# A four-layer graph network on one core: ranking on three groups a step, types staged early, edge network of paired weights and bf16 message parts

## The chip, the cores and the metric

The kernel runs on one core of one Trainium2 chip. The metric is the time of one execution in microseconds (us) of the device. TensorE is called PE in the profile, VectorE DVE, ScalarE ACT, GpSimd POOL, and SyncE, which issues most transfers here, SP. All five run their own instruction streams and meet only in semaphores.

## The reference

Four graph layers run over the same edges, each followed by an add and a layernorm. There are 12,500 nodes of 64 features and 200,000 edges.

```
x = layernorm(x + sage(x, edges))            # two mean aggregations of h[src] by dst, 64x64 weights
x = layernorm(x + propagate(x, edges))       # 3 x: norm * x[dst] summed by src, add, l2 norm; mean of 4
x = layernorm(x + attention(x, edges, type)) # 2 hops: softmax over the edges of a source node
# the last one, whose inner loop is rewritten here
h = relu([x[dst], edge_attr] @ W1 + b1)      # 64 + 32 -> 64
m = relu(h @ W2 + b2)                        # 64 -> 64
x = layernorm(x + segment_sum(m, dst) / max(count, 1) + x)
```

## The kernel before

**Blocks, chunks, groups.** Nodes are cut into 98 blocks of 128 (`KB`). Edges of one pair of blocks are put four by four (`C = 4`) into chunks, 128 chunks make a group, and there are 544 groups (`NG`), all edges of a group having one common block at one end. So a gather of node rows is a product of a one-hot matrix with that block's rows, and a scatter-add is a product with a one-hot of the other sort.

**Unrolled loops.** Every pass is a block in which each engine runs its own `schedule(engine, n, unroll, lead, extra, step)`: the first `unroll` steps are written out, then a loop of `unroll` steps a turn, then the rest. `step(t, u, turn)` has a running number `t` and `u = t mod unroll`. `block_of` (L885) loads the block numbers of the next 1 or 8 groups from the table `tblk` into registers (TENSOR_LOAD in the order of instructions).

**Ranking (L390 to L558), 392 steps of 512 edges.** Each edge gets its place in the sorted order. PE turns one-hots over (L503) and spreads keys (L513), counts pairs of blocks in a running 98x98 table in PSUM (L525) and looks the running count up (L528); ACT copies the table to SBUF between two pairs of columns (`snapshot`, L467), DVE compares keys (L435), picks the count (L440, L442) and adds (L443, L446), POOL issues four indirect scatters a step (L555). DVE builds the one-hots (L424) of step t+1, then works on step t to its end.

**Expansion (L902 to L971), five passes of 544 groups.** PE spreads a row of places over 128 partitions (`spread`, L891) into one of two PSUM banks, DVE makes a one-hot of it (L941), PE multiplies it with the block's rows held as three bf16 parts of 64 (L928, 4 products of 192 columns), ACT evicts (L951) and SP stores 2 groups at a time (L964). With `keep` (the first and the third pass) SP also stores the one-hots (L961). PE spreads group t+1 ahead of the products of group t.

**Expansion of the attention layer (`expand_attention`, L1162 to L1256), two passes of 544 groups.** ACT and POOL widen stored one-hots to f32 in turns (`widen`, L1172; ACT the even groups, two ahead; POOL the odd ones), PE multiplies (L1191), ACT evicts in two pieces (L1210, L1213), DVE picks each edge's type with four SCALAR_TENSOR_TENSOR (L1229). At u = 0 of 8 groups ACT first waits for all of DVE's picks so far and then copies the types of the next 8 groups (L1202) into the one buffer `relf_x[0]`; in the same step, behind it, it widens group t+2.

**Edge network (`edge_mlp_pass`, L1577 to L1690), 544 groups.** For group t PE turns the edge attributes over (`turn_over`, L1649, 4 f32 transposes), makes the hidden layer in PSUM (L1660: three bf16 products of 512 columns; L1663: one f32 product of 512 columns with `w3b`), the messages (L1674: four f32 products of 64 columns with `w3c`, whose 65th row is the bias) and the sum by head (L1683: four f32 products of 64 columns). ACT evicts three times (L1621, L1626 with relu, L1635 with relu), DVE makes a one-hot (L1600) and adds to `acc` (L1611). An f32 product is two MATMUL instructions here, a transpose one.

## Time and profile before

| | |
|---|---|
| median of 3 runs | 18231.95 us (18223.07 to 18246.58) |
| the profiled execution | 18205.87 us, span 18204.1 us |
| busy, share of the span | PE 70%, DVE 66%, ACT 37%, POOL 33% |
| mean granted PE clock | 0.743 of full speed |

| stage | from, to (us) | steps |
|---|---|---|
| ranking | 566 to 2950 | 392 |
| expansions of layers 1 and 2 (one-hots) | 3843 to 4527, 5344 to 5921, 6772 to 7460, 8252 to 8848, 9644 to 10240 | 5 x 544 |
| expansions of layer 3 (products) | 11154 to 11744, 13472 to 14062 | 2 x 544 |
| edge network | 15872 to 18134 | 544 |

Shares of busy time are means over stages with different limits, so each stage is read by itself: the time of a step is the length of a stretch divided by the steps in it, and the wait that comes back in every step says what sets it. An idle time is given with the engine whose work ended it ("<-").

### The profile page before, as it was taken

To read this page: it belongs to the slowest core of one execution; us is meant where nothing else is said; L and a number is where in the kernel's file an instruction comes from. 1 tells how busy PE (TensorE), PEld (TensorE's weight loads), DVE (VectorE), ACT (ScalarE), POOL (GpSimd) and SP (SyncE) were. 2 spreads that over 40 slices of the span, in tenths; PEclk is the share of its full clock that TensorE was granted. 3 is DMA by queue.
4 is the path that set the end of the run, shared out by engine and by line. 5 is a ranking of instruction groups with operands and counts; after the bars stand their busy time and mean duration, and the time that the engine had idled before them with its cause. 6 is when DMAs were issued, how large, how long until landed. Compare 5 with 4: busy or idle time off the path is not lost. (4 is left out here: it accounts for less than half of the span.)

```text
span 18204.1 us, 364394 instructions
## 1 busy us (share of the span) xinstructions
PE 12661.2 (70%) x82800; PEld 9431.9 (52%) x82801; DVE 12053.0 (66%) x53426; ACT 6678.4 (37%) x15897; POOL 6097.3 (33%) x6481
## 2 busy tenths in 40 slices
PE   2666665347657547646656656888877888699998
PEld 2555554324543334333333335777767777466665
DVE  6766665445876875787787787888878888622222
ACT  0122221035027016206305303666656666333333
POOL 0466666700730740460470371233312333100000
PEclk9655555566569566657657757999989999799999
DMA  4000002376554556664564564633347333211111
GB/s 182 18 23 23 23 23 72 117 238 252 154 121 185 156 114 257 196 144 153 164 149 147 165 152 138 215 94 94 92 121 228 95 94 92 49 51 48 50 49 45
DMA packets 1294207, 2178.25 MB, mean 120 GB/s; under 512 B 170128, under 2 KB 944976, under 8 KB 1293520
## 3 DMA queue, kind: packets, MB, share of 16 engines
q1 hardware_dynamic: 999888, 1423.12, 23.0%
q0 software_dynamic: 293888, 751.22, 16.9%
q14 instruction: 386, 3.16, 0.1%
q8 instruction: 45, 0.74, 0.0%
HBM read 1193.57 MB, written 980.15 MB: 119 GB/s over the span
## 5 line engine op out<-in xcount | busy, mean ns | idle before, releaser
L994 POOL DMA_INDIRECT work<-msg,gidx x2720 | 2621.5, 964 | 4646.6 <-ACT gidx L983 3913.5
L1060 PE MATMUL ps<-work,za 128*128 128x192 bf16 x10880 | 1847.7, 348 | 1771.0 <-DVE za L1012 1068.7
L941 DVE TENSOR_SCALAR work<-ps,iota_p 128x512 bf16<-128x512 f32 x2720 | 1991.3, 749 | 1159.0 <-PE ps L891 1146.3
L951 ACT CAST work<-ps 128x768 bf16<-128x768 f32 x2720 | 2108.3, 800 | 1215.3 <-PE ps L928 1192.5
L1060 PEld LDWEIGHTS ps<-work,za 128*128 128x128 bf16 x10880 | 1292.4, 132 | 2168.3 <-DVE za L1012 1176.8
L928 PE MATMUL ps<-za,work 128*128 x10880 | 1755.2, 298 | 682.0 <-DVE work L941 652.1
L1012 DVE TENSOR_SCALAR za<-iota,za 128x128 bf16<-128x128 bf16 x10880 | 2143.6, 286 | 25.2 <-ACT za L986 25.2
L928 PEld LDWEIGHTS ps<-za,work 128*128 128x128 bf16 x10880 | 1016.5, 115 | 1721.2 <-issue 1672.6
L555 POOL DMA_INDIRECT rec_a<-work x1568 | 1579.1, 1007 | 826.3 <-DVE work L446 439.0
L1308 POOL DMA_INDIRECT work<-msg,gidx x1088 | 1028.1, 945 | 2109.6 <-ACT gidx L1318 1842.2
L1600 DVE TENSOR_TENSOR za<-iota,loc_b 128x512 f32<-128x512 bf16 x544 | 376.3, 692 | 1775.2 <-PE ps L1683 1774.7
L1424 DVE SCALAR_TENSOR_TENSOR work<-work,ps 128x96 f32<-128x96 f32 x4352 | 1106.5, 310 | 552.2 <-issue 264.7
L1028 DVE TENSOR_REDUCE work<-ps 128x64 f32<-128x192 f32 x2720 | 956.5, 352 | 570.8 <-PE ps L1060 464.5
L1387 PE MATMUL ps<-work,za 128*128 128x65 f32 x8704 | 1232.8, 288 | 26.0 <-ACT za L1335 3.1
L1387 PEld LDWEIGHTS ps<-work,za 128*128 128x128 f32 x8704 | 1133.3, 203 | 173.4 <-ACT za L1335 150.9
L1191 PE MATMUL ps<-za,work 128*128 x8704 | 1014.3, 277 | 189.1 <-ACT work L1172 189.0
L1229 DVE SCALAR_TENSOR_TENSOR work<-iota_n,work 128x32 f32<-128x32 f32 x4352 | 969.5, 288 | 223.1 <-ACT work L1213 219.0
L1191 PEld LDWEIGHTS ps<-za,work 128*128 128x128 f32 x8704 | 989.7, 193 | 213.7 <-issue 211.3
L891 PE MATMUL ps<-rows_b,ident 68*128 68x512 bf16 x1632 | 797.8, 489 | 233.7 <-PEq L174 217.2
L1335 ACT COPY za<-ps 128x512 f32<-128x512 f32 x1088 | 636.7, 585 | 864.7 <-PE ps L1377 863.3
L528 PE MATMUL ps<-work 98*128 98x98 f32 x3136 | 892.5, 440 | 0.0
L1346 ACT ACTIVATE za<-za,work 128x512 f32<-128x512 f32 x1088 | 778.3, 715 | 235.8 <-DVE work L1468 235.8
(264 smaller groups left out, 23875.8 us busy)
## 6 DMA issues: line engine op xcount, KB each, us to landing
msg<-work SPq DMA_DIRECT2D x1360, 384.0 KB, 2.4
work<-oh_kept_b SPq DMA_DIRECT2D x408, 512.0 KB, 3.9
msg<-work SPq DMA_DIRECT2D x544, 264.0 KB, 2.8
za<-oh_kept_a SPq DMA_DIRECT2D x272, 512.0 KB, 3.9
oh_kept_a<-work SPq DMA_DIRECT2D x272, 256.0 KB, 2.5
oh_kept_b<-work SPq DMA_DIRECT2D x272, 256.0 KB, 2.5
work<-msg,gidx POOLq DMA_INDIRECT x3808
rec_a<-nodes SPq DMA_DIRECT2D x68, 576.0 KB, 16.4
```

The source lines that it names most:

```text
L555: pool.indirect_dma_start(rec_a[:, :], bass.IndirectOffsetOnAxis(nidx[f][:, k:k + 1], 0), stage[f][:, k * RW:(k + 1) * RW], None).then_inc ...
L928: last = nc.tensor.matmul(to, oht(u)[:, j * P:(j + 1) * P], T3[:, bass.ds(blk[0][u], 1), :], start=True, stop=True)
L941: nc.vector.tensor_scalar(oht(u), ps[u % 2], iota_p[:], None, ALU.is_equal).then_inc(q["oht"], 1)
L951: nc.scalar.copy(EV[u // 2][:, (u % 2) * C * W3:(u % 2 + 1) * C * W3].rearrange("p (h w) -> p h w", h=2), ps2[1 + u % 2][:].rearrange("p ( ...
L994: pool.indirect_dma_start(M[u][:, k * C * W3:(k + 1) * C * W3], None, msg3[:, :], bass.IndirectOffsetOnAxis(gidx[u][:, k:k + 1], 0)).then_ ...
L1012: last = nc.vector.tensor_scalar(S[u % 4][:, j * P:(j + 1) * P], iota16[:, :], locf[u // 4][:, k:k + 1], None, ALU.is_equal)
L1060: last = nc.tensor.matmul(ps[4 + u % 4][:, 0:W3], S[u % 4][:, j * P:(j + 1) * P], m[:, j * W3:(j + 1) * W3], start=(j == 0), stop=(j == C ...
L1191: last = nc.tensor.matmul(ps[2 + u % 4][:, j * 98:(j + 1) * 98], OHT_x[u % 4][:, j * P:(j + 1) * P], T98[:, bass.ds(blk[0][u], 1), :], sta ...
L1229: nc.vector.scalar_tensor_tensor(out=junk_x[u % 2][:, j * REL:(j + 1) * REL], in0=iota_n[:, 0:REL], scalar=relf_x[0][:, u * C + j:u * C + ...
L1308: pool.indirect_dma_start(Ma[u][:, k * C * WA:(k + 1) * C * WA], None, msg[WA][:, :], bass.IndirectOffsetOnAxis(gidx[u][:, k:k + 1], 0)).t ...
L1387: last = nc.tensor.matmul(ps[6 + u % 2][:, 0:D + 1], SW[u % 2][:, j * P:(j + 1) * P], m[:, j * WA:j * WA + D + 1], start=(j == 0), stop=(j ...
L1424: nc.vector.scalar_tensor_tensor(out=junk_a[u % 2][:, j * 3 * REL:(j + 1) * 3 * REL], in0=iota3, scalar=relf_a[u // 8][:, (u % 8) * C + j: ...
```

## The change

It has four parts, and the rest of the program (gathers, sort of the second order, layernorms, the second attention pass) is as it was.

1. Ranking: one-hots have four buffers and are made two steps ahead; DVE's step compares for group t, picks for group t-1, builds one-hots for t+2, and finishes t-1; `eq` has four buffers, so the four comparisons don't wait for one another; `snapshot` waits for the counting products alone (new semaphore `cn`).
2. Expansion of layers 1 and 2: four row banks instead of two (ps0, ps1, ps6, ps7), `spread` three groups ahead.
3. Expansion of layer 3: two buffers of types; ACT copies those of the next 8 groups four groups ahead, and waits only for picks 8 groups old.
4. Edge network, rewritten: POOL packs the attributes of 8 groups; one transpose of 128x128 a group; `w3b` and `w3c` stand in blocks on a diagonal, so that a 128-row product does two or four edges of a chunk; biases are bf16 products of 3 rows; ACT copies the group's table rows to `own_u` (so PE reads no registers); messages are cut into three bf16 parts (ACT high and middle, DVE rest and low), and the sum by head is four bf16 products of 192 columns, reduced by DVE. `rouse` issues products that nobody reads: 24 at the start, and 8 at every 16th group.

```diff
@@ ranking
+        eq = [lay.take(2 * P) for _ in range(C)]
+        hs4, hd4 = ([a[f // 2][:, (f % 2) * C * KB:(f % 2 + 1) * C * KB] for f in range(4)] for a in (hs, hd))
...
                 def snapshot(t, m):
-                    act.wait_ge(q_r["mm"], 2 * t + m)
+                    act.wait_ge(q_r["cn"], 2 * t + m)
@@ expansion of layers 1 and 2
+            row_bank = [ps[0], ps[1], ps[6], ps[7]]
...
                     def spread(t, u, turn):
-                        need(pe, q["oht"], b0 + t - 1)
-                        row_to_all(o, ps[u % 2], u, turn).then_inc(q["row"], 1)
+                        if there(t - 4, NG):
+                            pe.wait_ge(q["oht"], b0 + t - 3)
+                        row_to_all(o, row_bank[u % 4], u, turn).then_inc(q["row"], 1)
                     def step(t, u, turn):
-                        if there(t + 1, NG):
-                            spread(t + 1, (u + 1) % 8, turn + (u + 1) // 8)
+                        if there(t + 3, NG):
+                            spread(t + 3, (u + 3) % 8, turn + (u + 3) // 8)
@@ expansion of layer 3, ScalarE
-                        if u == 0:
-                            need(act, q["q"], C * (b0 + t))
-                            nc.scalar.copy(relf_x[0], rel[o][:, bass.ds(t * C, 8 * C)]).then_inc(q["rf"], 1)
+                    def types(t, f):
+                        if there(t - 16, NG):
+                            act.wait_ge(q["q"], C * (b0 + t - 8))
+                        nc.scalar.copy(relf_x[f], rel[o][:, bass.ds(t * C, 8 * C)]).then_inc(q["rf"], 1)
...
+                        if u == 4 and there(t + 4, NG):
+                            types(t + 4, 1 - u16 // 8)
@@ edge network, TensorE
+                    def rouse(bank, n):
+
+                        for _ in range(n):
+                            nc.tensor.matmul(bank, ident16[:], U3[:, 0:8, 0:D], start=True, stop=True)
...
+                        if u == 0:
+                            rouse(ps[u % 2], 24 if static(t) and t == 0 else 8)
+                        nc.tensor.transpose(ps[u % 2][:, 0:P], attr[u // 8][:, (u % 8) * P:(u % 8 + 1) * P], ident[:]
+                                            ).then_inc(q["et"], 1)
...
+                        nc.tensor.matmul(ps[2 + u % 2][:, 0:2 * P], b1[:, 0:P], ones3[:], start=True, stop=False)
+                        for h in range(2):
+                            nc.tensor.matmul(ps[2 + u % 2][:, h * P:(h + 1) * P], wts["w3b"][:, h * P:(h + 1) * P],
+                                             eaT[u % 4], start=False, stop=False)
...
+                        for s in range(2):
+                            for j in range(3):
+                                last = nc.tensor.matmul(ps[2 + u % 2][s * D:(s + 1) * D, 0:2 * P],
+                                                        own_u[u % 4][:, j * D:(j + 1) * D], e[:, s],
+                                                        start=False, stop=(j == 2))
...
+                    def step(t, u, turn):
                         if there(t + 1, NG):
+                            turn_over(t + 1, (u + 1) % 16, turn + (u + 1) // 16)
+                        if there(t - 1, NG):
+                            messages(t - 1, u + 15)
                         if there(t, NG):
+                            hidden(t, u, turn)
+                        if there(t - 4, NG):
+                            by_head(t - 4, u + 12)
```

The other engines of the edge network, a step each: ACT does `table(t)` (128x192 bf16), `turned(t)` (128x128 f32), `hidden(t-1)` (relu, 128x256 f32), `high_part(t-2)` (relu, 128x256 to bf16), `middle_part(t-3)` (128x256 to bf16). DVE does `rest(t+4)` (SCALAR_TENSOR_TENSOR, 128x256), a reduction of 128x192, the one-hot of t+4 (128x512, now bf16), `low_part(t+3)` (128x256) and `add(t)` (128x64). Block numbers are loaded for 8 groups at a time by ACT and DVE.

**DVE in the ranking.** These are DVE's rows of one step before (s_r_own is DVE's own chain, s_r_mm PE's look-up, s_r_k the spread keys).

```order
L424 TENSOR_TENSOR za<-iota,nodes 128x392 [waits s_r_mm,s_r_t]
L424 TENSOR_TENSOR za<-iota,nodes 128x392
L435 SCALAR_TENSOR_TENSOR work<-ps,work,za 128x128 [waits s_r_k]
L435 SCALAR_TENSOR_TENSOR work<-ps,work,za 128x256 [waits s_r_own]
L435 SCALAR_TENSOR_TENSOR work<-ps,work,za 128x128 [waits s_r_own]
L435 SCALAR_TENSOR_TENSOR work<-ps,work,za 128x256 [waits s_r_own]
L440 TENSOR_TENSOR work<-ps,za 128x392 [waits s_r_own,s_r_mm]
L442 TENSOR_REDUCE work<-work 128x4 [waits s_r_own]
L443 TENSOR_TENSOR work<-work 128x4 [waits s_r_own]
L446 TENSOR_TENSOR work<-work,nodes 128x4 [waits s_r_own]
```

And these are the rows of one step of the changed kernel.

```order
L437 SCALAR_TENSOR_TENSOR work<-ps,work,za 128x128 [waits s_r_k,s_r_own]
L437 SCALAR_TENSOR_TENSOR work<-ps,work,za 128x256
L437 SCALAR_TENSOR_TENSOR work<-ps,work,za 128x128
L437 SCALAR_TENSOR_TENSOR work<-ps,work,za 128x256
L443 TENSOR_TENSOR work<-ps,za 128x392 [waits s_r_mm]
L448 TENSOR_TENSOR work<-work,nodes 128x4 [waits s_r_own]
L452 TENSOR_REDUCE work<-work 128x4 [waits s_r_own]
L425 TENSOR_TENSOR za<-iota,nodes 128x392 [waits s_r_mm,s_r_t]
L425 TENSOR_TENSOR za<-iota,nodes 128x392
L459 TENSOR_TENSOR work<-work 128x4 [waits s_r_own]
```

The work is the same; the one-hots (L424, now L425) have moved behind the pick, and the wait for PE's look-up (s_r_mm, now at L443) is for the step before.

**PE at the start of an expansion pass.** Before, one row more than its products need is spread (rows_a is the table of places, s_e_oht DVE's one-hots, s_e_ev ACT's evictions).

```order
L891 MATMUL ps<-rows_a,ident 128x512 x2
L885 TENSOR_LOAD tblk
L928 ISA [waits s_e_oht]
L928 MATMUL ps<-za,work 128x192 x4
L891 MATMUL ps<-rows_a,ident 128x512 [waits s_e_oht]
```

In the changed kernel:

```order
L905 MATMUL ps<-rows_a,ident 128x512 x4
L899 TENSOR_LOAD tblk
L944 ISA [waits s_e_oht]
L944 MATMUL ps<-za,work 128x192 x4
L905 MATMUL ps<-rows_a,ident 128x512 [waits s_e_oht]
```

Two more rows stand ahead of the load of block numbers; the load itself stays right ahead of the products at every 8th group.

**PE in one group of the edge network.** Before (s_m_hc, s_m_mc, s_m_ec are ACT's three evictions, s_m_oh DVE's one-hot):

```order
L1663 MATMUL ps<-work,w_w3b 64x512
L1674 MATMUL ps<-w_w3c,work 128x64 [waits s_m_mc,s_m_hc]
L1674 MATMUL ps<-w_w3c,work 128x64 x3
L1683 MATMUL ps<-work,za 128x64 [waits s_m_oh,s_m_mc]
L1683 MATMUL ps<-work,za 128x64 x3
L1649 MATMUL ps<-ident,za 32x128 [waits s_m_ec]
L1649 MATMUL ps<-ident,za 32x128 x3
L885 TENSOR_LOAD tblk
L1660 ISA [waits s_m_hc,s_m_ec,s_ml1]
L1660 MATMUL ps<-work,nodes 64x512
```

Two more pairs of L1660, like the last two rows, follow before the next L1663. In the changed kernel one group is:

```order
L1754 MATMUL ps<-ident,za 128x128 [waits s_m_ec]
L1783 MATMUL ps<-work,ones 128x256 [waits s_m_rest,s_m_hc]
L1785 MATMUL ps<-w_w3c,work 128x128 x2
L1765 MATMUL ps<-ones,work 128x256 [waits s_m_hc,s_m_u,s_m_ec]
L1767 MATMUL ps<-work,w_w3b 128x128 x2
L1773 MATMUL ps<-work 64x256 x6
L1795 MATMUL ps<-work,za 128x192 [waits s_m_sum,s_m_oh,s_m_lo]
L1795 MATMUL ps<-work,za 128x192 x3
```

There is no load of block numbers on PE any more, the products by head (L1795) are for the group four back, and each wait is for work that another engine began at least a PE block earlier.

## Rows read from the trace of the kernel before

**Rows 1.** Stretch of the ranking: busy PE, PEld, DVE, ACT, POOL; PE clock; DMA.

```profile
966.00:1366.00 400.00, 276.23 (x1316) 217.25 (x1315) 270.35 (x924) 89.92 (x396) 265.45 (x264) 0.50 0.09 23
```

**Rows 2.** Timeline, ranking: start, us, engine, line, [idle before <-releaser].

```profile
1499.79 0.57 DVE L440 TENSOR_TENSOR work<-ps,za 128x392 f32<-128x392 f32 x1 [1.28 <-PE ps L528]
...
1502.38 1.17 POOL L555 DMA_INDIRECT rec_a<-work  x1 [0.97 <-DVE work L446]
```

**Rows 3.** Timeline of POOL, first steps of the ranking.

```profile
573.78 1.13 POOL L555 DMA_INDIRECT rec_a<-work  x1 [27.77 <-DVE work L446]
...
577.75 0.95 POOL L555 DMA_INDIRECT rec_a<-work  x1 [0.30 <-issue]
579.18 0.98 POOL L555 DMA_INDIRECT rec_a<-work  x1 [0.47 <-issue]
```

**Rows 4.** Line L941 by stretch, passes 1, 2 and 4: DVE busy (one-hots), clock, DMA.

```profile
3900.00:4500.00 600.00, 348.88 (x473) 0.68 0.69 258
5400.00:5900.00 500.00, 338.96 (x470) 0.90 0.50 185
...
8300.00:8840.00 540.00, 359.07 (x491) 0.83 0.48 178
```

**Rows 5.** Timeline, second expansion pass, at PE's load of block numbers.

```profile
5702.05 0.50 PE L928 MATMUL ps<-za,work 128*128 x4
...
5702.64 0.39 PE L891 MATMUL ps<-rows_a,ident 68*128 68x512 bf16 x1
...
5704.10 0.50 PE L928 MATMUL ps<-za,work 128*128 x4 [1.08 <-DVE work L941]
...
5704.44 0.38 PE L891 MATMUL ps<-rows_a,ident 68*128 68x512 bf16 x1
...
5704.74 1.50 ACT L951 CAST work<-ps 128x768 bf16<-128x768 f32 x2 [1.30 <-PE ps L928]
```

**Rows 6.** Timeline, first expansion pass (one-hots kept), the same place.

```profile
4306.36 0.39 PE L891 MATMUL ps<-rows_a,ident 68*128 68x512 bf16 x1
...
4308.34 0.82 PE L928 MATMUL ps<-za,work 128*128 x4 [1.60 <-DVE work L941]
...
4309.38 0.85 PE L928 MATMUL ps<-za,work 128*128 x4
```

**Rows 7.** Timeline, expansion of layer 3, where the types are copied.

```profile
11408.19 0.22 ACT L1202 CAST work<-rel_b 128x32 f32 x1 [1.57 <-DVE work L1229]
11409.16 7.38 PE L1191 MATMUL ps<-za,work 128*128 x64 [1.21 <-ACT work L1172]
11417.87 0.35 PE L1191 MATMUL ps<-za,work 128*128 x1 [1.33 <-ACT work L1172]
```

**Rows 8.** As rows 1: expansion of layer 3, then edge network.

```profile
11160.00:11740.00 580.00, 496.60 (x4281) 484.75 (x4281) 478.87 (x4275) 421.82 (x1406) 166.66 (x268) 1.00 0.78 245
...
16966.00:17966.00 1000.00, 1000.00 (x6060) 621.19 (x6059) 215.34 (x485) 374.81 (x727) 0.00 (x0) 1.00 0.17 50
```

**Rows 9.** Timeline of PE, one group of the edge network.

```profile
17003.87 0.83 PE L1660 MATMUL ps<-work,nodes 128*64 128x512 bf16 x3
17004.63 1.07 PE L1663 MATMUL ps<-work,w_w3b 32*64 32x512 f32 x2
17005.63 1.11 PE L1674 MATMUL ps<-w_w3c,work 65*128 65x64 f32 x8
17006.57 1.06 PE L1683 MATMUL ps<-work,za 128*128 128x64 f32 x8
17007.46 0.60 PE L1649 MATMUL ps<-ident,za 128*32 128x128 f32 x4
17007.99 0.83 PE L1660 MATMUL ps<-work,nodes 128*64 128x512 bf16 x3
```

**Rows 10.** Groups by line and form, edge network: count | busy us, mean ns | idle before.

```profile
L1600 DVE TENSOR_TENSOR za<-iota,loc_b 128x512 f32<-128x512 bf16 x243 | 168.2, 692 | 787.4 <-PE ps L1683 787.4
...
L1635 ACT ACTIVATE work<-ps 128x256 f32<-128x256 f32 x242 | 92.7, 383 | 107.7 <-PE ps L1674 107.7
```

More of the change, by code:

```diff
@@ L446, in step @@
-                    nc.vector.tensor_tensor(nidx[f][:, 0:C], found[h], padoff[:, bass.ds(t * C, C)],
-                                            ALU.add).then_inc(q_r["ix"], 1)
+                    h, f, p, g = u % 2, u % 4, (u + 1) % 2, (u + 3) % 4
+                    c.wait()
+                    if there(t, NQ):
+                        dve.wait_ge(q_r["k"], t + 1)
+                        for k in range(C):
+                            w = P * (1 + k % 2)
+                            row = ps[3 + h][:, (k + 1) * P - w:(k + 1) * P]
+                            c.inc(nc.vector.scalar_tensor_tensor(
+                                out=eq[k][:, 0:w], in0=row, scalar=own_key[f][:, k:k + 1], in1=mask2[:, 2 * P - w:2 * P],
+                                op0=ALU.is_equal, op1=ALU.mult, accum_out=inner[h][:, k:k + 1]))
@@ new lines, in step @@
+                    ranked = c.n
+                    if there(t - 1, NQ):
+                        dve.wait_ge(q_r["mm"], 2 * t)
+                        c.inc(nc.vector.tensor_tensor(look, ps[5 + p][:, 0:C * KB], hd4[g], ALU.mult))
+                    looked = c.n
+                    if there(t, NQ):
+                        c.wait_for(ranked)
+                        dve.sem_inc(q_r["kc"], 1)
+                        c.inc(nc.vector.tensor_tensor(base[h], inner[h], padoff[:, bass.ds(t * C, C)], ALU.add))
@@ new lines, in step @@
+                    if there(t - 1, NQ):
+                        c.wait_for(looked)
+                        dve.sem_inc(q_r["lk"], 1)
+                        c.inc(nc.vector.tensor_reduce(found[p], look.rearrange("p (g n) -> p g n", n=KB), AX, ALU.add))
+                    if there(t + 2, NQ):
+                        one_hots(t + 2, u + 2)
+                    if there(t - 1, NQ):
+                        c.wait()
+                        if there(t - 5, NQ):
+                            dve.wait_ge(s_sc[g], 64 * (turn + (u + 3) // 4 - 1))
+                        nc.vector.tensor_tensor(nidx[g][:, 0:C], found[p], base[p], ALU.add).then_inc(q_r["ix"], 1)
@@ L930, in step @@
                         last.then_inc(q["mm"], 1)
-                    spread(0, 0, 0)
-                    schedule(pe, NG, 8, 1, 0, step)
+                    for t in range(3):
+                        spread(t, t, 0)
+                    schedule(pe, NG, 8, 3, 0, step)
                 @block.vector
@@ L1616, in _, with table @@
+                    for t in range(-4, 0):
+                        step(t, t % 8, -1)
+                    schedule(dve, NG, 8, 4, 0, step)
                 @block.scalar
                 def _(act):
+                    blk = [None]
+                    def table(t, u):
+                        if u % 8 == 0:
+                            blk[0] = block_of(mybir.EngineType.Activation, o, t, 8)
+                        if there(t - 4, NG):
+                            act.wait_ge(q["h"], t - 3)
+                        nc.scalar.copy(own_u[u % 4].unsqueeze(1), U3[:, bass.ds(blk[0][u % 8], 1), :]).then_inc(q["u"], 1)
@@ new lines, in by_head @@
+                    def by_head(t, u):
+                        pe.wait_ge(q["lo"], t + 1)
+                        pe.wait_ge(q["oh"], t + 1)
+                        if there(t - 2, NG):
+                            pe.wait_ge(q["sum"], t - 1)
+                        for j in range(C):
+                            last = nc.tensor.matmul(ps[6 + u % 2][:, 0:W3], Sm[u % 4][:, j * P:(j + 1) * P],
+                                                    ME[u % 4][:, j, :], start=(j == 0), stop=(j == C - 1))
+                        last.then_inc(q["out"], 1)
@@ L1677, in step @@
-                        if there(t - 1, NG):
-                            v = (u + 1) % 2
-                            pe.wait_ge(q["mc"], t)
-                            pe.wait_ge(q["oh"], t)
-                            need(pe, q["acc"], t - 2)
-                            for j in range(C):
-                                last = nc.tensor.matmul(ps[6 + v][:, 0:D], Sm[(u + 3) % 4][:, j * P:(j + 1) * P],
-                                                        ME[v][:, j * D:(j + 1) * D], start=(j == 0), stop=(j == C - 1))
-                            last.then_inc(q["out"], 1)
+                            hidden(t, u, turn)
```

252 lines of the change are left out of this document (146 added, 106 removed).

## The prediction

> **What bounds the kernel now.** The page's shares hide that each pass has its own limit, so I cut the span into stages by the first and last start of their lines, read the busy time by engine for a stretch of each, then the timeline over a few steps, and looked for the wait that comes back in every step. Four stages are touched.
>
> *Ranking.* In 400 us POOL issues 264 scatters, four a step, so a step takes 6.06 us; PE is busy 4.19, DVE 4.10 and POOL 4.02 of it, none of them full [rows 1]. The timeline shows a ring: DVE stands 1.28 us before its pick (L440) because PE's look-up for the same group ends late, and POOL stands 0.97 us before each step's first scatter because DVE's last row (L446) comes after that pick [rows 2].
>
> *Expansions of layers 1 and 2.* Length over one-hots gives 1.27 us a group in the first pass, 1.06 in the second, 1.10 in the fourth [rows 4]; the third reads like the first (both keep one-hots), the fifth like the fourth. DVE needs 0.75 of that and ACT, back to back, 0.75. With two row banks, a row can be spread only behind the products of the group before, and those wait for DVE, which waits for a row. Once in 8 groups the load of block numbers comes on top: from the spread to the next products 1.46 us pass [rows 5], 1.98 where one-hots are kept [rows 6]. The reader should see there that the idle time is put down to DVE, whose one-hot was long ready: it is the load.
>
> *Expansion of layer 3.* PE does 64 instructions (8 groups) in 7.38 us without a gap, then stands 1.21 to 1.33 us; a round is 8.71 us [rows 7]. ACT stands 1.57 us for DVE's last pick, copies the types, and only then widens the group that PE waits for. PE's own table load shows no gap within the 64, as PE is behind its instruction stream there.
>
> *Edge network.* PE is busy 1000 of 1000 us at full clock, DVE 215, ACT 375 [rows 8]: PE alone sets 4.12 us a group [rows 9].
>
> **The change, part by part.** The sum is made against the profiled execution, 18205.87 us, which lies 26 below the median of the runs, 18231.95; the last line is on the scale of the median.
>
> *1. Ranking.* DVE's pick now is for the group before, so PE's look-up has a step of time, and PE no longer waits for a snapshot behind its own look-ups. DVE does as many instructions as before: 4.10 busy plus short waits, about 4.7. PE 4.2 to 4.4. So POOL is next: it issues four scatters and three waits a step. Unheld, three scatters took 3.97 us and the fourth with the next step's waits 1.43, that is 5.40 [rows 3]; this had a long first scatter (1.13, otherwise 0.95 to 0.98), without which it is 5.22. In mid-pass the first scatter also is long, 1.17 [rows 2], while DVE builds one-hots. I take 5.40, because the one-hots still run beside some scatter: (6.06 - 5.40) x 392 = 259 us. Bounds: 5.22 gives 329; 5.60, with some waits left, 180. The Trainium skill, SBUF — State Buffer, "Who interferes with whom", says that a tensor_tensor on DVE takes only the read side of the port pair shared with GpSimd and so should not hold up descriptor writing; by that rule 5.22 and 329 would be the sum, and the row's 1.17 against 0.96 speaks against relying on it.
>
> *2. Expansions.* Rows now lie ready for three groups, so DVE and PE no longer wait for each other. ACT is next. After PE starts the last products of a round, the spread comes 0.59 later, the next products 1.46 after it, and their eviction starts 0.64 after that: 2.69 us [rows 5]. ACT still has two evictions to do (1.50, the x2 row there), as it has two PSUM places, so it stands 1.19 us once in 8 groups: (8 x 0.75 + 1.19)/8 = 0.90 us a group at full clock. With 1.98 for 1.46 [rows 6] it is 0.96. At half clock PE is the limit: 1.04 us from products to products [rows 6]. If that ran unbroken, PE's stream is ahead and the table load is hidden (1.04 in all); if not, (8 x 1.04 + 1.19)/8 = 1.19, or 1.25 with one-hots kept. The granted clock says how much time is at which level (2.4 GHz being 1.00 and 1.2 GHz 0.50): 0.68, 0.90 and 0.83 [rows 4], so 36%, 80% and 66% at the high one. Weighing with today's shares gives 1.15, 0.96 and 1.00 if the load is exposed (294 us in all), 1.01, 0.93 and 0.95 if it is hidden (some 510). I take 1.09, 0.95 and 0.97: 2 x 0.18 + 0.11 + 2 x 0.13 = 0.73 a group, x 544 = 397 us. Bounds: full clock everywhere, 2 x 0.31 + 0.16 + 2 x 0.20 = 1.18, 642 us; half clock and exposed load, nothing gained. Transfers take 0.69 of their engines' time in a kept pass; at 1.09 us that is 0.80, about what layer 3 already runs at, 0.78 [rows 4, 8].
>
> *3. Types staged early.* ACT's wait is for picks 8 groups old, so it ends nothing. PE's floor is 7.38 a round [rows 7]. DVE is busy 0.83 and ACT 0.73 of 8.71, 7.2 and 6.3 us [rows 8], so DVE is close behind, and transfers would go from 0.78 to 0.88. I take 7.75: 0.96 x 136 rounds = 131 us. Bounds: 7.38 gives 181, no gain 0. Four more instructions cost nothing: ACT has 2 us to spare in a round.
>
> *4. Edge network.* PE's price per instruction from one group [rows 9]: three bf16 products of 512 in 0.76, so 0.13 for 256 columns; f32 with 64 columns 0.94/8 = 0.12 and 0.89/8 = 0.11; f32 transposes of 128 columns 0.53/4 = 0.13; f32 of 512 columns 0.50. The new group: transpose 0.13; eight bf16 products of 256 columns (six with the table, two biases) 0.90 to 1.01, the low end by the four products of 192 in 0.34 [rows 5]; four of 192 columns 0.34; four f32 products of 128, eight instructions, between 0.11 (64 columns) and 0.13 (128), 0.9 to 1.07; the unread products 8 x 0.25 in 16 groups, 0.13. Sum 2.4 to 2.7. The five ACT instructions: three of 256 at 0.38, two smaller, under 1.7 with the table load under 1.9. DVE: one-hot 0.69, and from its pace 0.35 for each of two 256-column steps, 0.3 for the reduction, 0.22 for the addition: 1.9 (0.69 and 0.38 stand in [rows 10]), with table loads and five waits 2.3. Both stay under PE, and stages lie a step or more apart, so PE sets 2.6 us: (4.12 - 2.6) x 544 = 827 us, less 10 for the first 24 unread products and the longer fill: 817. Bounds: 2.42 gives 925; 3.1, with hand-offs on the path, 555.
>
> Sum: 259 + 397 + 131 + 817 = 1604 us; 18206 - 1604 = 16602, on the median's scale 16,630 us.
>
> **Rivals.**
> *A, the expansions stay with a half-clocked PE.* Each round keeps a stop of PE for the table load (1.60 us idle in the kept pass [rows 6]), and after it the products read 0.82 instead of 0.50. If denser work doesn't lift the clock and the load stays exposed, the passes give 50 us instead of 397: 16,980. For it: the kept passes are at 0.68 now. Against: the second pass has nearly the same stop and holds 0.90 [rows 4]. The Trainium skill, TensorE: Matmul & The Clock Gate, "HAM oscillation — how this bites in real kernels", says that bursts parted by waits fall back to the low clock again and again; by it this rival would be the rule in all five passes, and the 0.90 of the second pass does not agree.
> *B, the edge network is held by hand-offs or DVE.* DVE's five instructions wait for four different signals of PE and ACT in one order; if a group takes 3.2 us, the part gives 500: 16,950. For it: DVE at 2.3 has 0.3 to spare. Against: everything is two or more steps ahead in the order.
> *C, staging types does nothing,* because PE's table load (1.46 with its spread [rows 5]) comes out where ACT's wait was: 16,760. Against: no gap shows within the 64 products.
> *D, everything meets its floor:* expansions 560, edge network 900, ranking 300: 16,340.
> *E, slower.* PE runs the edge network at half clock, since it now waits for others: 2.6 becomes 5.2, and with 0.5 us of waits 5.7 a group: 1.58 x 544 = 860 us lost against 787 won elsewhere: 18,305. It decides from 5.6 us a group up. Against: layer 3 holds clock 1.00 with PE busy 0.86 of the time [rows 8].
>
> **How the numbers follow.** Forecast 0.56, A 0.14, B 0.12, C 0.06, D 0.08, E 0.03, A and B together 0.01. The range reaches to A and B with some of their spread, and to D: 16,350 to 17,080. 0.2% (36 us) is about what a measurement of this kernel can tell from no change; only E ends slower, and between it and the others hardly anything: faster 0.96, same 0.01, slower 0.03.
>
> **What would show it.** Ranking: POOL's idle time before a step's first scatter gone, 5.4 us a step, DVE's wait for the look-up gone. Expansions: DVE no longer waits for rows; ACT stands about 1.2 us once in 8 groups; a wait of two evictions at PE. Layer 3: no ACT wait before the types, PE nearly full. Edge network: 2.6 us a group, PE full at clock 1.00. Wrong if ranking shows a new wait of POOL for DVE, if the clock in the expansions is under 0.7, or if the edge network's PE stands for DVE or ACT.

## The result, and the profile after

| | before | after |
|---|---|---|
| median | 18233.37 us (18223.07 to 18246.58, 4 runs) | 17124.4 us (17104.94 to 17136.54, 4 runs) |
| ratio, 95% interval | | 0.9393 (0.9381 to 0.9405) |
| profiled execution, span | 18205.87, 18204.1 us | 17117.83, 17115.6 us |

The change gains 1109 us (1088 between the profiled executions), where 1604 were forecast; 17,124 lies 44 us above the range. Each stage is measured below from the first to the last start of its main line, one execution each. The five rows add up to 1114 us; the rest of the program took 26 us longer in the second execution.

| stage | before | after | change | forecast |
|---|---|---|---|---|
| ranking | 2377 | 2035 | -342 | -259 |
| five expansions of layers 1 and 2 | 3141 | 2994 | -147 | -397 |
| two expansions of layer 3 | 1181 | 1166 | -15 | -131 |
| second attention pass, untouched | 1556 | 1653 | **+97** | 0 |
| edge network | 2242 | 1535 | -707 | -817 |

The stages by window, in the order ranking, passes 1, 2 and 4 of the expansions (columns as in [rows 1]):

```profile
966.00:1366.00 400.00, 305.15 (x1541) 255.36 (x1540) 276.91 (x1079) 105.11 (x462) 306.10 (x309) 0.50 0.10 27
3560.00:4080.00 520.00, 401.15 (x2346) 233.79 (x2344) 343.31 (x471) 362.84 (x470) 0.00 (x0) 0.81 0.80 296
4950.00:5450.00 500.00, 386.66 (x2340) 223.32 (x2339) 340.55 (x469) 360.14 (x468) 0.00 (x0) 0.84 0.50 184
7850.00:8350.00 500.00, 395.29 (x2299) 232.80 (x2297) 335.58 (x460) 357.40 (x460) 0.00 (x0) 0.80 0.49 180
```

*Ranking.* 309 scatters in 400 us are 5.18 us a step. POOL's timeline answers to [rows 2] and [rows 3]:

```profile
1504.70 0.95 POOL L568 DMA_INDIRECT rec_a<-work  x1 [0.31 <-issue]
1505.96 0.96 POOL L568 DMA_INDIRECT rec_a<-work  x1 [0.30 <-issue]
1507.22 0.96 POOL L568 DMA_INDIRECT rec_a<-work  x1 [0.30 <-issue]
1508.49 1.18 POOL L568 DMA_INDIRECT rec_a<-work  x1 [0.30 <-issue]
```

Starts are 1.26 us apart and nobody is waited for: POOL's own issuing is the bound. The 1.18 is a long scatter of the kind that [rows 2] has first in its step. It runs, as that one did, beside DVE's one-hots:

```profile
1507.80 1.03 DVE L425 TENSOR_TENSOR za<-iota,nodes 128x392 bf16<-128x392 bf16 x2
```

The releasers of the whole line POOL L568 say in sum what ended its idle time (us, times):

```profile
  issue: 476.5, 1563
  DVE work L459: 29.8, 3
```

*Expansions of layers 1 and 2.* A round of 8 groups in the second pass, where [rows 5] stood, PE first and then ACT:

```profile
5211.24 0.39 PE L905 MATMUL ps<-rows_a,ident 68*128 68x512 bf16 x1
5212.88 0.50 PE L944 MATMUL ps<-za,work 128*128 x4 [1.25 <-DVE work L958]
```

```profile
5213.51 6.25 ACT L968 CAST work<-ps 128x768 bf16<-128x768 f32 x8 [1.53 <-PE ps L944]
5221.37 2.42 ACT L968 CAST work<-ps 128x768 bf16<-128x768 f32 x3 [1.61 <-PE ps L944]
```

From the spread to the next products it is 1.64 us. ACT does 8 evictions back to back (0.78 each) and then stands: 7.86 us a round. DVE's one-hots are long ready, and the name in the bracket is only the last semaphore; what stands in PE's program there is the load of block numbers.

*Layer 3.* The row of the types (L1219) has no wait any more; the wait stands a few rows behind it, at the widening of one-hots, and PE stops at every fourth group instead of every eighth [rows 7]:

```profile
10908.38 0.25 ACT L1219 CAST work<-rel_b 128x32 f32 x1
...
10911.68 0.62 ACT L1189 CAST work<-work 128x512 f32<-128x512 bf16 x1 [1.23 <-DMA work<-oh_kept_b]
```

```profile
10903.49 3.81 PE L1208 MATMUL ps<-za,work 128*128 x32 [0.64 <-ACT work L1189]
10907.85 3.81 PE L1208 MATMUL ps<-za,work 128*128 x32 [0.55 <-ACT work L1189]
10912.58 3.81 PE L1208 MATMUL ps<-za,work 128*128 x32 [0.92 <-ACT work L1189]
```

Who waited for whom, in 540 us of that pass (total, times, longest):

```profile
POOL work L1189 <- DMA work<-oh_kept_b: 238.5, 81, 3.9
...
ACT work L1189 <- DMA work<-oh_kept_b: 97.7, 111, 1.7
```

*Second attention pass.* Its code is the same. Once in its 16-group turn DVE stands for nothing that the profile shows; after the change it stands twice, a few instructions apart:

```profile
14341.88 0.31 DVE L1448 SCALAR_TENSOR_TENSOR work<-work,ps 128x96 f32<-128x96 f32 x1 [5.11 <-issue]
...
14344.14 0.32 DVE L1448 SCALAR_TENSOR_TENSOR work<-work,ps 128x96 f32<-128x96 f32 x1 [1.70 <-issue]
```

In 1000 us of the pass this wait was 85.1 us, 21 times, before, and is

```profile
DVE work L1448 <- issue: 144.7, 42, 5.9
```

The DMA queue that the profile calls "instruction" tells more. In the same stretches of 1000 us it moved, before and after,

```profile
q14 instruction: 107, 0.88, 0.3%
q14 instruction: 122, 1.00, 0.3%
```

and in the whole pass 165 packets before and 196 after, that is one more in each of the 31 turns of the loop. In every one of the 31 turns before, such a packet starts 1.90 to 1.97 us ahead of the end of DVE's stop; after, one starts 2.02 to 2.10 us ahead of the end of the long stop, and one 1.7 to 2.2 us ahead of the end of the short one. So the stop reads as a wait for code, though the record doesn't say which engine's code a packet holds.

*Edge network.* One group on PE, to set beside [rows 9]:

```profile
16300.75 0.27 PE L1754 MATMUL ps<-ident,za 128*128 128x128 f32 x1
16300.97 0.28 PE L1783 MATMUL ps<-work,ones 3*128 3x256 bf16 x1
16301.17 0.71 PE L1785 MATMUL ps<-w_w3c,work 128*128 128x128 f32 x4
16301.82 0.28 PE L1765 MATMUL ps<-ones,work 3*128 3x256 bf16 x1
16302.03 0.71 PE L1767 MATMUL ps<-work,w_w3b 128*128 128x128 f32 x4
16302.67 0.53 PE L1773 MATMUL ps<-work 128*64 128x256 bf16 x6
16303.12 0.51 PE L1795 MATMUL ps<-work,za 128*128 128x192 bf16 x4
16303.47 0.27 PE L1754 MATMUL ps<-ident,za 128*128 128x128 f32 x1
```

```profile
15800.00:16800.00 1000.00, 997.27 (x7577) 680.45 (x7575) 626.15 (x1763) 488.76 (x1760) 47.24 (x44) 1.00 0.24 72
```

PE is full at clock 1.00, as in [rows 8], and a group takes 2.72 us, or 2.83 with its share of the unread products.

### The profile page after: what moved, and what is told of

Read it like the earlier page. It is cut to its first block and busy times, and to the rows that moved or that the text cites. A ratio compares the mean times of both kernels' runs of the same rounds, so it can differ in the third digit from the quotient of the medians.

```text
span 17115.6 us, 361104 instructions
## 1 busy us (share of the span) xinstructions
PE 11759.2 (69%) x80912; PEld 9128.9 (53%) x80913; DVE 12224.2 (71%) x55073; ACT 6594.9 (39%) x16986; POOL 6134.4 (36%) x6549
## 5 line engine op out<-in xcount | busy, mean ns | idle before, releaser
L944 PEld LDWEIGHTS ps<-za,work 128*128 128x128 bf16 x10880 | 1089.7, 115 | 1511.7 <-issue 1383.6
L568 POOL DMA_INDIRECT rec_a<-work x1568 | 1557.7, 993 | 506.9 <-issue 476.5
L1253 DVE SCALAR_TENSOR_TENSOR work<-iota_n,work 128x32 f32<-128x32 f32 x4352 | 850.9, 255 | 323.0 <-ACT work L1235 287.0
L437 DVE SCALAR_TENSOR_TENSOR work<-ps,work,za 128x128 f32<-128x128 f32 (+1 forms) x1568 | 561.4, 415 | 585.3 <-PE ps L524 585.2
```

The source lines that it names most:

```text
L568: pool.indirect_dma_start(rec_a[:, :], bass.IndirectOffsetOnAxis(nidx[f][:, k:k + 1], 0), stage[f][:, k * RW:(k + 1) * RW], None).then_inc ...
L944: last = nc.tensor.matmul(to, oht(u)[:, j * P:(j + 1) * P], T3[:, bass.ds(blk[0][u], 1), :], start=True, stop=True)
```

## The experiments

Ratios are to the kernel before, with 95% intervals.

| kernel | median, us | ratio |
|---|---|---|
| ranking alone | 17880.91 | 0.9812 (0.9796 to 0.9829) |
| expansions alone | 18047.71 | 0.9908 (0.9892 to 0.9925) |
| types alone | 18181.94 | 0.9977 (0.9967 to 0.9986) |
| edge network alone | 17527.44 | 0.9618 (0.9602 to 0.9634) |
| after, no unread products in the loop | 17022.19 | 0.9338 (0.9323 to 0.9354) |
| after, 5 memsets | 17000.33 | 0.9332 (0.9317 to 0.9348) |
| after, 64 memsets | 17020.88 | one run |
| after, 15 memsets | 16989.26 | one run |
| after, four load buffers | 16944.06 | 0.9295 (0.9280 to 0.9311) |
| the same, types part undone | 17124.84 | 0.9401 (0.9385 to 0.9416) |
| after, POOL copies table rows | 16305.76 | 0.8951 (0.8936 to 0.8966) |
| before, POOL copies table rows | 17478.86 | 0.9592 (0.9576 to 0.9608) |
| after, PE's stop filled | 16861.56 | 0.9252 (0.9237 to 0.9267) |
| four of these together | 16016.37 | 0.8787 (0.8773 to 0.8802) |

### Each part alone

Each kernel is the one before with the hunks of one part, for the ranking as an example:

```diff
-                    act.wait_ge(q_r["mm"], 2 * t + m)
+                    act.wait_ge(q_r["cn"], 2 * t + m)
...
+                    if there(t + 2, NQ):
+                        one_hots(t + 2, u + 2)
```

> The kernel before with the ranking part of the change alone. Theory (each part acts in its own stage, as the two traces read): the ranking takes 2035 us instead of 2377, 5.19 us a step, the rest is as before; 342 us faster, ratio 0.981. Rival (the forecast's size): POOL's first scatter of a step stays long beside DVE's one-hots, 5.40 us a step, 259 us, ratio 0.986. The second attention pass stays at 1565 us from first to last start: this part makes DVE's program five instructions shorter, which should not matter.

> The kernel before with the expansion part alone (four row banks, rows spread three groups ahead). Theory (the load of block numbers stops PE in every round of 8 groups whatever is spread ahead): the five passes fall from 3141 us together to about 2993, by 148 us, most of it in the first and the third, which keep one-hots; ratio 0.992. Rival (the forecast's size): 397 us, ratio 0.978. The granted clock in the second pass falls below the 0.90 of before if denser waiting is its cause, and stays 0.90 if the drop in the changed kernel came from elsewhere. The second attention pass stays at 1565 us, as DVE's program keeps its length.

> The kernel before with the types part alone. Theory (ACT's wait for the picks is replaced by a wait for the load of kept one-hots, and the longer DVE program of this part moves DVE's attention loop to a place where its code takes longer to arrive): the two expansions of layer 3 gain 14 us together, the second attention pass goes from 1565 to about 1660 us, so the kernel is about 80 us slower, ratio 1.0045. Rival 1 (the attention pass is slowed by another part, by the transfers or by the clock): 14 us faster, ratio 0.999. Rival 2 (forecast): 131 us faster, 0.993.

> The kernel before with the edge network part alone. Theory (own stage only): 2.84 us a group with the unread products, 713 us faster, ratio 0.961, and the second attention pass stays at 1565 us, since what is rewritten lies behind it in every program. Rival: part of the 97 us that the second attention pass lost comes from this part (other shapes of the weights in SBUF, more loads at the start): it reads 1600 us or more, ratio 0.963 or above.

Ranking 346 us by the medians, stage 2041: the floor is POOL's own. Expansions 179 us, stages 2976. Edge network 699 us, stage again 1535. Types 45 us faster, not slower: the layer-3 passes took 572.5 and 572.2 us (36 together), and the second attention pass stayed at 1556. So my theory that the longer DVE program of the types part slows that pass was wrong as put: in all four kernels it takes 1548 to 1556 us. The four gains sum to 1269 us, and together they give 1109; 97 of the missing 160 are that pass, which is slow in the combination only. Layer 3 explains some 25 more: 1166 us in the changed kernel's profiled execution is high, as six variants with the same code there took 1138 to 1146 us, so that its part is worth about 40 us in the combination too. The expansions also vary, 2976 to 3029 us in eight executions of the new code (the 2976 is the kernel with this part alone) and 3141 to 3163 in four of the old. The last 40 us are within that.

The granted clock of the second expansion pass was 0.82 to 0.83 in all four, so the 0.90 of [rows 4] was the exception; where the old code ran again (ranking, types and edge network alone), this pass took 594 to 595 us instead of 577.

### Where the code of DVE lies

```diff
         def l1_end(c):
+            for _ in range(5):
+                c.link(nc.vector.memset(scrap[:], 0.0))
```

> The changed kernel with five one-column memsets of an unused tile on DVE ahead of the layer-3 expansions. They put DVE's loop of the second attention pass at the instruction number that it has in the kernel with the types part alone, where the pass took 1556 us. Theory (where DVE's loop lies decides how its code arrives): the pass falls from 1653 to about 1555 us, the kernel is 97 us faster, ratio 0.994. Rival (it is the place of another engine's code, or of the whole program in memory, or chance): 1653 us again, ratio 1.000.

> The changed kernel with 64 one-column memsets of an unused tile on DVE ahead of the layer-3 expansions, instead of 5. Theory 1 (what counts is DVE's place within a stretch of 64 instructions): the second attention pass takes 1653 us again. Theory 2 (it counts within a longer stretch, or not by a fixed one): 1555 us.

> The changed kernel with 15 one-column memsets of an unused tile on DVE ahead of the layer-3 expansions. DVE's loop of the second attention pass then starts at the same instruction number as in the kernel whose table rows POOL copies, where the pass was slow (1654 us). Theory 1 (the number alone decides): 1650 us again. Theory 2 (other things of the program's layout count too): about 1555 us.

Five memsets of one column make the kernel 124 us faster, of which the second attention pass, now 1554 us, is 99; in the same 1000 us as above DVE's wait reads

```profile
DVE work L1451 <- issue: 90.0, 22, 4.8
```

With 64 memsets it takes 1550, but the first attention pass goes from 1553 to 1587, by a wait on another line (29.2 us in 1000, 21 times); with 15 it is 1549 and the first 1551. Where the expansions are those with POOL's copies, DVE has the same 15 instructions more ahead of that loop, and the pass took 1654. So what stands ahead of the loop decides, and DVE's place alone doesn't. It isn't chance either: the five variants of the changed kernel without memsets took 1650 to 1654 us in this pass, the three with them 1549 to 1554. The instruction queue parts them in the same way: the slow second passes, in the changed kernel and in those five, have 196 or 197 packets, and the fast ones 165 to 167 in every kernel. So the pass is slow where a turn needs one more transfer of code. Which layouts need it isn't known, and the 34 us of the first pass with 64 memsets come without one (166 packets).

### Two waits in one place: layer 3

```diff
-        OH_x = [lay.take(4 * C * P // 2).bitcast(BF16) for _ in range(2)]
+        OH_x = [lay.take(4 * C * P // 2).bitcast(BF16) for _ in range(2)]
+        OH_x += [ZA[:, k:k + 4 * C * P // 2].bitcast(BF16) for k in (NB * 98, NB * 98 + 4 * C * P // 2)]
...
-                        if there(t + 2, QG):
-                            load(t + 2, u)
+                        if there(t + 3, QG):
+                            load(t + 3, (u + 3) % 4)
```

> The changed kernel with four buffers for the kept one-hots of layer 3 instead of two (two more in the free end of the table's tile) and the load three quarters of a buffer turn ahead of its use instead of one and a fraction. Theory (after the types part the expansion waits for those loads): PE's stops before every fourth group go, a round of 8 groups takes PE's 7.4 to 7.8 us instead of 8.5, each pass falls from 583 to between 505 and 530 us, 110 to 150 us faster, ratio 0.992. Rival 1 (transfers are the bound, 0.84 of their engines' time already): passes stay at 575 to 585, ratio 0.999. Rival 2 (PE's own load of block numbers, 1.2 us once in 8 groups, comes out instead): 570 us a pass, ratio 0.998.

The passes take 499.8 and 502.5 us, 164 less than after the change, and PE runs without a gap:

```profile
10899.77 17.45 PE L1209 MATMUL ps<-za,work 128*128 x152
```

```profile
10730.00:11200.00 470.00, 468.31 (x4110) 463.17 (x4109) 432.48 (x4107) 394.55 (x1348) 158.22 (x257) 1.00 0.91 291
```

That is 7.35 us for 64, PE's floor, with transfers at 0.91: both rivals fall. The 152 products span at least two loads of block numbers, and neither shows as a gap. In this kernel I undid the types part:

```diff
-                        if u == 4 and there(t + 4, NG):
-                            types(t + 4, 1 - u16 // 8)
+                        if u == 0:
+                            need(act, q["q"], C * (b0 + t))
+                            nc.scalar.copy(relf_x[u16 // 8], rel[o][:, bass.ds(t * C, 8 * C)]).then_inc(q["rf"], 1)
```

> The changed kernel with four buffers for the kept one-hots, as before, but with the types part undone: ACT copies the types at the start of 8 groups and only after all of DVE's picks so far. Theory (two waits were in line for the same place, the types and the loads, and the change took away only the first): with the second one gone the first comes out again, PE stands about 1.2 us in 8 groups, a pass takes 575 to 590 us instead of 500, ratio to the kernel before 0.938. Rival (the types part was worth nothing, the loads alone were the limit): 500 to 515 us a pass, ratio 0.930.

Passes of 581.0 and 582.2 us; PE's old stop is back, with ACT's wait for the picks:

```profile
10906.23 7.38 PE L1209 MATMUL ps<-za,work 128*128 x64 [1.17 <-ACT work L1190]
```

```profile
10905.26 0.22 ACT L1226 CAST work<-rel_b 128x32 f32 x1 [1.40 <-DVE work L1254]
```

So either wait alone holds the pass at 570 to 590 us. The types part was worth 15 to 40 us by itself, and 161 (1163 - 1002) once the loads are early.

### The load of block numbers on PE

```diff
-                        if u == 0:
-                            blk[0] = block_of(mybir.EngineType.PE, o, t, 8)
+                        pe.wait_ge(q["own"], b0 + t + 1)
...
-                                                    T3[:, bass.ds(blk[0][u], 1), :], start=True, stop=True)
+                                                    own_t[u % 4], start=True, stop=True)
...
+                        if u == 0:
+                            blk[0] = block_of(mybir.EngineType.Pool, o, t, 8)
+                        if there(t - 4, NG):
+                            pool_wait(pool, q["mm"], b0 + t - 3)
+                        nc.gpsimd.tensor_copy(own_t[u % 4].unsqueeze(1), T3[:, bass.ds(blk[0][u], 1), :]
+                                              ).then_inc(q["own"], 1)
```

> The changed kernel with the expansions of layers 1 and 2 rid of the load of block numbers on PE: POOL, idle there, loads them and copies each group's table rows (128 x 192) to one of four small buffers, which PE reads. Theory (that load stops PE, and with it ACT and DVE, once in 8 groups): the stop of 1.6 us goes, a round at full clock takes 8 x 0.78 = 6.3 us instead of 7.9, and the five passes fall from 2994 us to 2500 or less, at least 400 us faster, ratio 0.975. Rival 1 (the half-granted clock is the limit): the clock falls further without stops, passes stay above 0.98 us a group, 2670 us or more, gain under 330. Rival 2 (POOL's copies hold up DVE's one-hots at their shared port): DVE's 0.75 us one-hot becomes 0.9 or longer and the gain is under 200 us.

> The kernel before with one edit: in the expansions of layers 1 and 2 POOL loads the block numbers and copies the table rows for PE. The two row banks and the spread one group ahead stay as they were. Theory (PE's load was the whole limit; four row banks matter little without it, since PE is no longer late): the five passes fall from about 3150 us to 2500 or less, ratio 0.965 or below, clock near 1.00 in them. Rival (both are needed: with two banks DVE waits for a row that is spread behind the products that wait for DVE, 0.75 + 0.38 us and two hand-offs): passes stay at 0.95 us a group or more, 2600 us or more, ratio 0.970 or above.

819 us faster than the changed kernel by the medians. The five passes take 2210 us. First a kept pass (one that also stores its one-hots), then one without, and ACT in it:

```profile
3560.00:3960.00 400.00, 312.92 (x2261) 171.30 (x2259) 318.52 (x453) 338.98 (x452) 152.05 (x452) 1.00 1.01 371
4850.00:5200.00 350.00, 320.40 (x2288) 171.47 (x2288) 327.44 (x459) 338.17 (x459) 153.17 (x458) 1.00 0.69 257
```

```profile
5002.45 5.91 ACT L979 CAST work<-ps 128x768 bf16<-128x768 f32 x8 [0.21 <-PE ps L942]
5008.56 1.50 ACT L979 CAST work<-ps 128x768 bf16<-128x768 f32 x2 [0.21 <-PE ps L942]
```

Kept passes run at 0.88 us a group with their transfers full (1.01), the others at 0.76 to 0.77 with ACT nearly full. Both rivals fall: the clock is 1.00, and POOL's copies leave the one-hot at 749 ns:

```profile
L969 DVE TENSOR_SCALAR work<-ps,iota_p 128x512 bf16<-128x512 f32 x459 | 328.4, 749 | 22.6 <-PE ps L906 12.5
...
L958 POOL COPY work<-za 128x192 bf16 x458 | 153.4, 347 | 196.9 <-PE ps L942 196.9
```

With two row banks (the kernel before plus POOL's copies) the passes take 2411 us, 0.88 to 0.90 us a group. So most of the gain doesn't need the four banks, but they are worth 200 us on top, more than the 165 that they give alone. The edit also gives PE fixed addresses for its rows; what that is worth by itself isn't measured, but the stop came once in 8 groups, where the load stands, and not in every group.

The third kernel leaves the load where it is and only fills PE's stop:

```diff
+                        if u == 3:
+                            for _ in range(7):
+                                nc.tensor.matmul(row_bank[u % 4][:, 0:2 * W3], ident16[:], T3[:, 0:2, :],
+                                                 start=True, stop=True)
                         row_to_all(o, row_bank[u % 4], u, turn).then_inc(q["row"], 1)
```

> The changed kernel with seven unread products of 384 columns ahead of PE's load of block numbers, once in 8 groups, in the expansions of layers 1 and 2 (about 1.1 us of PE work laid before the stop; they write the row bank that the next spread overwrites). The load and its place stay. Theory (the half-granted clock in these passes comes from PE's stops; time goes half to the stop and half to the clock): the granted clock rises from 0.80 to 0.95 or more, a round takes 7.9 us in all rounds, the two kept passes fall from 622 to 560 us and the others from 583 to 540, 200 to 260 us faster, ratio 0.987. Rival 1 (the clock has another cause): it stays at 0.72 to 0.84 and the products make each round up to 1.1 us longer, 374 us slower at the most. Rival 2 (PE's queue is then ahead, and the load is hidden behind the unread products as in layer 3): 7.0 us a round or less, 450 us or more faster.

263 us faster, at passes of 590, 534, 578, 533 and 532 us; the two kept ones were expected at 560, and gave less. ACT's stop is what it was, since the filling takes as long as the stop did (PE's products now follow the spread 0.64 us later, not 1.64, so the load runs beside queued work). The clock is not:

```profile
5212.49 6.28 ACT L972 CAST work<-ps 128x768 bf16<-128x768 f32 x8 [1.61 <-PE ps L948]
```

```profile
3560.00:4080.00 520.00, 414.84 (x2802) 220.57 (x2801) 342.27 (x477) 359.59 (x478) 0.00 (x0) 0.98 0.81 300
4950.00:5400.00 450.00, 390.27 (x2686) 204.72 (x2686) 332.15 (x457) 344.17 (x458) 0.00 (x0) 1.00 0.54 200
```

So of the 784 us (2994 - 2210) that the load cost the changed kernel, 227 (2994 - 2767) were the clock that fell behind the stops, and the rest went with the load. The Trainium skill, TensorE: Matmul & The Clock Gate, "HAM oscillation — how this bites in real kernels", says that bursts parted by waits drop back to the low clock again and again; its example waits for a DMA, and longer than PE does here. The pair of runs agrees with it in direction: in the second pass the clock is 0.84 with the gap and 1.00 with it filled.

### The unread products

```diff
-                        if u == 0:
-                            rouse(ps[u % 2], 24 if static(t) and t == 0 else 8)
+                        if static(t) and t == 0:
+                            rouse(ps[u % 2], 24)
```

> The changed kernel without the eight unread products at every 16th group of the edge network (the 24 at its start stay). Theory: PE is full in that stage, so the clock stays at 1.00 without them and each costs its own 0.2 us: 2.83 becomes about 2.73 us a group, 55 us faster, ratio 0.997. Rival: the unread products keep the clock up; without them the granted clock falls in part of the stage, which takes over 1600 us instead of 1535. All before the edge network is the same program, so the second attention pass should take 1653 us again, if that was no chance of one execution.

The edge network takes 1478 us instead of 1535, and the clock doesn't move:

```profile
15600.00:16900.00 1300.00, 1296.27 (x9992) 896.38 (x9991) 855.77 (x2379) 657.85 (x2380) 65.41 (x59) 1.00 0.24 75
```

They cost 0.105 us a group and do nothing there. The median fell by 102; beside these 57, layer 3 read 25 less in the same code.

### All four together

The edits are the diffs above: POOL's copies, four load buffers, no unread products in the loop, five memsets.

> The changed kernel with four edits together: table rows copied by POOL, four buffers for the kept one-hots of layer 3, no unread products inside the edge network, five memsets ahead of layer 3. If each keeps what it gave alone (819, 180, 102, 124 us by the medians; by stages 784, 164, 57, and 99 for the memsets): 17124 - 1104 = 16020 us by stages, ratio 0.879. The memsets are the unsure part, as POOL's edit also adds 15 instructions to DVE's program ahead of that pass: without their effect 16120 us, ratio 0.884.

16016 us, 1108 under the changed kernel, as the stages had summed; the second attention pass is at 1554.

## Why the prediction was wrong, point by point

1. *Ranking, 259 forecast, 342 measured.* Mechanism right: the pick's wait is gone and POOL's issuing sets the step. The term that was too large is "the fourth with the next step's waits 1.43", read from the first steps of the program: in mid-pass it is 1.26, 0.17 us less. The first three scatters take 3.93 us for my 3.97. There I took a long scatter in every step; it comes in half of them, now as the third of the four (over 1.05 us in 191 of the 392 steps, 1.10 on the mean, against 0.96 for the others). The Trainium skill, SBUF — State Buffer, "Who interferes with whom", says that a tensor_tensor on DVE takes only the read side of the port pair and so leaves descriptor writing alone. The other reading, by that rule, gave 5.22 us and 329, near the measured 5.19 and 342. But the trace doesn't agree with its reason: of the 196 long scatters 195 run beside DVE's one-hots, and with no long one the step would take four times 1.26, 5.05 us. That 5.22 comes so near is luck. What makes a scatter long isn't shown, as a third of the short ones also touch the one-hots.
2. *Expansions, 397 forecast, 147 measured: the largest miss.* Three steps failed. First, "it stands 1.19 us": ACT stands 1.53 to 1.61 and evicts at 0.78, which makes 7.86 us a round for the forecast's 7.19. Second, the 0.96 of a kept pass at full clock: the kernel with PE's stop filled, at clock 0.98, needs 1.09 there (520 us for 477 groups). Third, the value taken between "exposed" and "hidden" counted on the load going under at half clock. The windows of the second pass say it doesn't: with 0.98 us a group at full clock, 1.07 at 0.84 (500 us for 469) leaves 1.25 at half clock by the forecast's own weighing, the exposed value or more. (The granted clock is a share of time, and I weighed groups with it; weighed as time it leaves 1.31.) Nor did the clock rise; the 0.90 that I carried over from [rows 4] was 0.81 to 0.85 in every other execution of this pass in which the load's stop was left empty. That the load was the thing to remove stood in the rows, 1.46 and 1.98 us once in 8 groups, while I priced the row banks.
3. *Types, 131 forecast, 15 measured, about 40 in other executions.* The step that failed is "ACT's wait ends nothing, PE's floor is next". I checked PE, ACT, DVE and the transfers' share, but not how late each load is issued: a buffer of 4 groups is asked for again only when it has been widened, and in these passes the load takes 4.9 us to land (4.2 before the change), longer than PE's 3.81 for 4 groups. With four buffers it takes 5.1 but is asked for earlier, and no widening waits for it. Not rival C: PE's own load shows no gap in either kernel.
4. *Edge network, 817 forecast, 707 measured.* Mechanism right, PE full at 1.00, neither B nor E. The size off is the f32 products of 128 columns, 0.65 us for four where I took 0.11 to 0.13 each: inside the four, starts lie 0.21, 0.11 and 0.11 us apart, and the next product starts 0.21 behind the last (medians of 352 groups). So the price per instruction was right inside the run, and what I left out is 0.1 at either end of it. The transpose is 0.22 for 0.13; together 0.3 to 0.5 us more. The biases cost 0.21 each instead of 0.13. In the other direction, the six table products of 64 output rows take 0.45, 0.075 each, for the 0.13 of [rows 9].
5. *The untouched attention pass, 0 forecast, +97 measured.* A term that was missing: no rival had the rest of the program change. Without it the time would have been about 17,000 (the five memsets: 17000.33), inside the range, but by luck: three parts would still have missed by 110 us and more each, and the ranking's 83 us too many would have covered some of it.

Of the rivals, A named the mechanism of the expansions, half clock and an exposed load; its price of 50 us was too low, as the measured gain is 147 (165 with this part alone). C had nearly the result for the types, for a reason that no trace shows. B, D and E didn't happen.

## What to carry to other kernels

When a wait is taken away, look for the next one in line for the same place, transfers with their issue times included: here each of two waits hid the other, and either fix alone was worth almost nothing. An engine that others wait for should not read its own registers from memory inside the loop; an idle engine can do it and hand over the rows. Where PE had work queued, as in layer 3 with four buffers, the same load cost nothing. Add up untouched stages too, since code ahead of a large loop moved its cost by 6% here.

## What the runs showed that was not expected

- **A large loop on DVE stops for its code.** Once in each 16-group turn of the attention passes, mostly 3.9 to 4.8 us, before and after; in an unlucky layout about 5 and 1.7, with one more packet of the instruction queue a turn. Five idle instructions took 99 us off the pass.
- **The granted clock of the ranking tells nothing of its speed.** It reads 0.50 in the changed kernel and 1.00 in the ranking-alone kernel, with the same busy time and count. PE's f32 products of 128 columns (L524) start 0.213 us apart in both, where the edge network at clock 1.00 has 0.11. So the 1.00 is in the record and not in PE's pace, and the page's mean (0.744 and 0.828) doesn't order kernels:

```profile
966.00:1366.00 400.00, 304.62 (x1539) 255.15 (x1539) 274.62 (x1073) 104.68 (x461) 306.70 (x307) 1.00 0.10 27
```

- **Two sets of 64 output rows.** Six bf16 products of 256 columns, three into each half of the partitions, start in pairs 0.01 us apart, a pair every 0.10 to 0.12 us, 0.075 a product over the six. The 64-row products of [rows 9], all into one half, took 0.25 for 512 columns, and a product of 256 columns into all rows (of 3 input rows) took 0.21. Which two make a pair the trace doesn't show.
